# The inner recurrence on dense 32x32 squares, all token tiles through each stage together

## The chip, the cores and the metric

The kernel is one program on one core of a Trainium2 chip. A run is judged by its device time in microseconds (us), the median of several executions. One further execution was recorded by the hardware profiler, and every row below comes from that one.

## What is computed

One block of a perceiver: cross attention, then an attention block whose inner part is a recurrence over tokens, then a gated network with block-quantised weights. The change touches only the recurrence. Cut to it, with 512 tokens, 16 heads, 32 elements a head:

```
def _ttt_linear(x, wq, wk, wv, wo, lr_scale):
    q = (x @ wq.T).reshape(B, T, H, D)          # k, v likewise
    eff_lr = INNER_LR * lr_scale                # one rate for each head
    def step(W, qkv_t):                         # W: one 32x32 state for each head
        q_t, k_t, v_t = qkv_t
        out_t = einsum('bhij,bhj->bhi', W, q_t)
        err = einsum('bhij,bhj->bhi', W, k_t) - v_t
        W = W - eff_lr * einsum('bhi,bhj->bhij', err, k_t)
        return (W, out_t)
    W0 = zeros((B, H, D, D))
    _, outs = scan(step, W0, (qT, kT, vT))
    return outs @ wo.T
```

## The kernel before, in words

The program runs its stages one after another, each in a block that all engines enter and leave together: keys and maxima, attention weights (`weigh`), `project` (which makes `t.q_fm`, `t.k_fm` and `t.vk`), `ttt_recurrence`, `ttt_output_mlp`, `ffn`. Within a block each engine has its own list of instructions in a written order, and semaphores tie the lists together.

`ttt_recurrence` (L973) does not step token by token. The 512 tokens are four token tiles (`TT`) of 128, and each of those is four chunks (`NC`) of 32 tokens. Within a chunk, the 32 dependent steps of a head are the inverse of a 32x32 triangular matrix; between chunks, the 32x32 state of a head is carried. Of the 16 heads, four (`HF`) share a group of 128 features, and there are `FT` = 4 groups.

The matrices of 16 heads are kept as 128x128 squares: `kk`, `gm`, `x`, `y`, `tt`, `bm` hold, for one token tile, four groups of four squares of 128x128 (`quad`, L983), and of each square only the four 32x32 blocks on the diagonal (one for each chunk) are not zero. Masks (`t.up1`, `t.upper`, `t.level`) clear the rest. The list of PE (TensorE) for one token tile is:

- products of all tokens with all heads (L1022, L1024), from `k_bd` and `q_bd`, which VectorE (DVE) fills with masked columns at L1157;
- the inverse, by four doublings (`NL` = 4 levels): the transpose of `y` (L1036), evicted by ScalarE (ACT) as `x` (L1130); `bm` times `y` (L1043), evicted as `tt` (L1133); `x` times `tt` (L1051), which DVE subtracts from `y` (L1193);
- the inverse times values and keys (L1058), the transpose of `z` (L1063), the matrices that carry a state over a chunk (`mT`, `pm`, L1071, L1075), with masks in their eviction (L1209, L1212);
- the chain over four chunks: next state (L1090; on DVE L1220 and L1223), and the products of the state with `zT` and with `q` (L1097, L1101), then the products within a chunk (L1113) and the sum into `t.o_ttt` (L1231).

The four token tiles go through this list one after the other. All products are in full fp32. The code's line for such a product makes two pairs of instructions on PE: a weight load (LDWEIGHTS, engine PEld in the rows) and a matmul. In rows, a form such as 128*32 says that the array's part in use has 128 rows and 32 columns.

Of the kernel before, what the change touches and what calls it, by code (L numbers as in the profile page):

```python
# [5 lines left out]
ALU = mybir.AluOpType  # L6
# [6 lines left out]
P = 128  # L13
N = 512
# [958 lines left out]
def ttt_recurrence(nc, t, dram):  # L973
# [4 lines left out]


    with ExitStack() as ctx:  # L980
        sb = lambda name, shape: ctx.enter_context(nc.sbuf_tensor(name, shape, F32))
        sem = lambda name: t.semaphores.enter_context(nc.semaphore(name))
# [3 lines left out]
        k_eta = sb("k_eta", [P, D])  # L986
# [5 lines left out]
        pm = sb("pm", [P, NC, FT * P])  # L992
        w = sb("w_state", [P, NC + 1, FT * P])
        u = sb("u", [P, D])
        o1 = sb("o1", [P, D])
        lo = ctx.enter_context(nc.psum_tensor("tr_lo", [P, 4, 512], F32))
        up = ctx.enter_context(nc.psum_tensor("tr_up", [P, 4, 512], F32))
        S_ = {n: sem(f"tr_{n}") for n in (
            "bd", "kk_full", "kk_out", "kq_full", "gm_out", "y1", "b_lvl", "t_full", "t_out", "d_full", "y_out",
            "xT_full", "x_out", "kq_out", "uz_full", "u0_out", "z_out", "zT_full", "zT_out", "k_eta", "kz", "m_full", "w_base", "m_out",  # L1000
            "p_full", "p_out", "w_full", "w_out", "zw_full", "u_out", "qw_full", "o1_out", "in_full", "in_out", "w_carry", "tmpy")}
        ident4 = t.ident[:].unsqueeze(1).broadcast_to([P, 4, P])
        four = lambda ap: ap.rearrange("p (h d) -> p h d", h=4)
        spread = lambda tile: tile[:].unsqueeze(1).broadcast_to([P, 4, P])
        NL = len(LEVELS)
        block = ctx.enter_context(nc.Block())
# [6 lines left out]
        def _(pe):  # L1013
            wait = lambda s, v: pe.wait_ge(S_[s], v) if v else None
            for tok in range(TT):
                s = slice(tok * P, (tok + 1) * P)

                for f in range(FT):
                    wait("bd", 2 * HF * (FT * tok + f + 1))
                    if tok:  # L1020
                        wait("in_out", 4 * tok)
                    pe.matmul(lo[:, f, :], t.k_fm[:, f, s], k_bd[:, f, :], start=True, stop=True)\  # L1022
                      .then_inc(S_["kk_full"], 1)
                    pe.matmul(up[:, f, :], t.k_fm[:, f, s], q_bd[:, f, :], start=True, stop=True)\  # L1024
                      .then_inc(S_["kq_full"], 1)
                for n in range(NL):

                    for f in range(FT):
                        if n == 0:
                            wait("y1", tok * FT + f + 1)  # L1030
                            wait("kk_out", tok * FT + f + 1)
                        else:
                            wait("y_out", (tok * NL + n - 1) * FT + f + 1)
                        for h in range(HF):
                            r = slice(h * P, (h + 1) * P)
                            mm = pe.transpose(lo[:, f, r], y[:, f, r], t.ident[:])  # L1036
                        mm.then_inc(S_["xT_full"], 1)
                    for f in range(FT):
                        wait("b_lvl", (tok * NL + n) * FT + f + 1)
                        wait("x_out", (tok * NL + n) * FT + f + 1)  # L1040
                        for h in range(HF):
                            r = slice(h * P, (h + 1) * P)
                            mm = pe.matmul(lo[:, f, r], bm[:, f, r], y[:, f, r], start=True, stop=True)  # L1043
                        mm.then_inc(S_["t_full"], 1)
                    for f in range(FT):
                        wait("t_out", (tok * NL + n) * FT + f + 1)
                        if n == 0:
                            wait("kq_out", tok * FT + f + 1)
                        for h in range(HF):
                            r = slice(h * P, (h + 1) * P)  # L1050
                            mm = pe.matmul(up[:, f, r], x[:, f, r], tt[:, f, r], start=True, stop=True)  # L1051
                        mm.then_inc(S_["d_full"], 1)

                for f in range(FT):
                    wait("y_out", (tok * NL + NL - 1) * FT + f + 1)
                    for h in range(HF):
                        n = f * HF + h
                        mm = pe.matmul(lo[:, f, h * P:h * P + 2 * TD], y[:, f, h * P:(h + 1) * P], t.vk[:, tok, n, :],  # L1058
                                       start=True, stop=True)
                    mm.then_inc(S_["uz_full"], 1)  # L1060
# [651 lines left out]
```

## Time and profile before

| | |
|---|---|
| time, median of 3 runs | 2342.22 us (2341.18 to 2344.03) |
| the profiled execution's own time | 2341.38 us |
| its span, first to last instruction | 2339.6 us |
| mean granted TensorE clock | 0.982 |
| PE matmuls busy | 2235.0 us |
| PE weight loads busy | 1588.2 us |
| DVE busy | 1815.1 us |
| ACT busy | 916.0 us |

Busy times overlap between engines, and matmuls overlap each other, so that a busy PE is not PE at its peak. The profiled execution is 1.8 us longer than its span and 0.8 us shorter than the median.

### The profile page before, as it was taken

The numbers are of one execution on the slowest core, as the hardware profiler recorded it, in microseconds if no ns is written. First come the engines' busy times: TensorE is split into PE (matmuls) and PEld (weight loads), VectorE is DVE, ScalarE is ACT, GpSimd is POOL, SyncE is SP. The second block draws the span as 40 slices with busy tenths as digits, with TensorE's granted clock in tenths as the row PEclk, the third lists the DMA queues.
The fourth block names the chain that finished last, engine by engine and source line by source line (L and its number), as shares of the span: only waits on it lengthen the run. The fifth ranks groups of instructions, "written<-read, shape, count | busy, mean of one in ns | idle before, by whom it ended". The sixth has DMA issues, their size and how long they took to land. (4 is left out here: it accounts for less than half of the span.)

```text
span 2339.6 us, 38349 instructions
## 1 busy us (share of the span) xinstructions
PE 2235.0 (96%) x15560; PEld 1588.2 (68%) x15560; DVE 1815.1 (78%) x2359; ACT 916.0 (39%) x1305; POOL 428.4 (18%) x404
## 2 busy tenths in 40 slices
PE   5999999999998999999999999999989999979887
PEld 4888888888884555555555555555477889868676
DVE  4899999999998887877778787878746767662676
ACT  3323333233334455455455455545424232423321
POOL 0555555554533100000000000000030000024000
PEclk9999999999998999999999999999999999989898
DMA  6656566565545433343444333443220000070100
GB/s 162 190 190 202 195 195 202 190 207 180 177 158 196 128 121 120 124 126 118 126 119 120 121 125 118 127 123 119 66 68 19 1 1 1 1 252 5 50 1 18
DMA packets 152847, 278.56 MB, mean 119 GB/s; under 512 B 16224, under 2 KB 28512, under 8 KB 152672
## 3 DMA queue, kind: packets, MB, share of 16 engines
q1 hardware_dynamic: 152672, 276.11, 37.5%
q8 instruction: 124, 2.03, 0.4%
q14 instruction: 51, 0.42, 0.1%
HBM read 165.69 MB, written 110.36 MB: 118 GB/s over the span
## 5 line engine op out<-in xcount | busy, mean ns | idle before, releaser
L528 DVE TENSOR_TENSOR sums<-sums,probs 128x1024 f32<-128x1024 f32 x496 | 607.2, 1225 | 174.6 <-ACT probs L561 174.3
L561 ACT ACTIVATE probs<-sc 128x1024 f32<-128x1024 f32 x512 | 488.3, 1028 | 452.0 <-PE sc L587 452.0
L327 DVE TENSOR_REDUCE maxima<-sc 128x2 f32<-128x1024 f32 x512 | 598.0, 1225 | 51.6 <-PE sc L366 51.6
L384 PE MATMUL work_k<-ctxT,wkv 64*128 64x512 f32 x2304 | 612.0, 390 | 3.8 <-ACT ctxT L334 3.8
L386 PE MATMUL work_v<-wkv,ctxT 64*128 64x512 f32 x2304 | 612.0, 390 | 0.0
L386 PEld LDWEIGHTS work_v<-wkv,ctxT 64*128 64x128 f32 x2304 | 425.8, 185 | 79.5
L599 PE MATMUL po<-probs,v 128*64 128x512 f32 x2048 | 467.5, 598 | 0.0
L384 PEld LDWEIGHTS work_k<-ctxT,wkv 64*128 64x128 f32 x2304 | 425.8, 185 | 6.3 <-ACT ctxT L334 5.4
L584 PE MATMUL sc<-q,k_hi 64*128 64x512 f32 x2048 | 419.4, 407 | 0.7 <-ACT max_rows L554 0.7
L599 PEld LDWEIGHTS po<-probs,v 128*64 128x64 f32 x2048 | 135.7, 136 | 267.1 <-issue 196.5
L584 PEld LDWEIGHTS sc<-q,k_hi 64*128 64x128 f32 x2048 | 192.1, 185 | 145.0 <-issue 102.2
L342 ACT ACTIVATE k_hi<-work_k 128x512 fp32r<-128x512 f32 x128 | 76.7, 599 | 444.3 <-PE work_k L384 444.3
L310 POOL TENSOR_TENSOR k_lo<-k_out,k_hi 128x512 fp32r<-128x512 f32 x128 | 164.9, 1288 | 361.8 <-ACT k_out L345 361.8
L366 PE MATMUL sc<-k_hi,q 64*128 64x512 f32 x1024 | 204.5, 389 | 2.1 <-DVE maxima L327 1.6
L587 PE MATMUL sc<-max_rows,pick 64*128 64x512 f32 x1024 | 202.8, 392 | 0.0
L584 PE MATMUL sc<-q,k_lo 64*128 64x512 f32 x1024 | 201.9, 392 | 0.0
L840 POOL TENSOR_TENSOR twvT<-tw_raw,twvT 128x1024 fp32r<-128x1024 f32 x2 | 4.9, 2462 | 936.3 <-ACT twvT L848 936.3
L301 POOL TENSOR_TENSOR ctxT<-ctx_raw,ctxT 128x512 fp32r<-128x512 f32 x90 | 116.7, 1297 | 7.2
L366 PEld LDWEIGHTS sc<-k_hi,q 64*128 64x128 f32 x1024 | 99.7, 185 | 21.5 <-DVE maxima L327 2.6
L587 PEld LDWEIGHTS sc<-max_rows,pick 64*128 64x128 f32 x1024 | 95.5, 184 | 23.6
L584 PEld LDWEIGHTS sc<-q,k_lo 64*128 64x128 f32 x1024 | 97.1, 186 | 17.2
L350 ACT ACTIVATE v_out<-work_v 128x512 f32<-128x512 f32 x128 | 77.6, 606 | 0.0
(235 smaller groups left out, 2354.5 us busy)
## 6 DMA issues: line engine op xcount, KB each, us to landing
keys_hi<-k_hi SPq DMA_DIRECT2D x128, 256.0 KB, 2.0
keys_lo<-k_lo SPq DMA_DIRECT2D x128, 256.0 KB, 2.4
values<-v_out SPq DMA_DIRECT2D x32, 1024.0 KB, 4.8
k_hi<-keys_hi SPq DMA_DIRECT2D x128, 256.0 KB, 2.7
k_lo<-keys_lo SPq DMA_DIRECT2D x128, 256.0 KB, 3.0
v<-values SPq DMA_DIRECT2D x128, 256.0 KB, 2.7
ctx_raw<-in_ctx SPq DMA_DIRECT2D x32, 768.0 KB, 9.6
w_raw<-in_L_attn_w SPq DMA_DIRECT2D x8, 1024.0 KB, 13.1
```

What stands on the lines that cost most here:

```text
L301: pool.tensor_tensor(ctxT[:, j % 2, 1, c], t.ctx_raw[:, j % 2, c], f32(ctxT[:, j % 2, 0, c]), ALU.subtract)\
L310: pool.tensor_tensor(k_lo[:, pair % KEY_SLOTS, :], k_out[:, pair % 2, :], f32(k_hi[:, pair % KEY_SLOTS, :]), ALU.subtract).then_inc(k_lo_d ...
L327: dve.tensor_reduce(t.maxima[:, j, qt, :, g], sc[:, m % 2], AX.X, ALU.max).then_inc(sc_free, 1)
L350: act.activation(v_out[:, half, :, kt, :], work_v[:, pair % 2, :].rearrange("p (g d) -> p g d", d=P), ACT.Copy).then_inc(v_free, 1)
L366: mm = pe.matmul(sc[:, m % 2, h, :], t.q[r, 0, g, qt * P:(qt + 1) * P], k_hi[r, pair % KEY_SLOTS, :], start=True, stop=True)
L384: k = pe.matmul(work_k[:, pair % 2, :], t.wkv[upper, a, c, g * P:(g + 1) * P], ctxT[upper, j % 2, b, c, :], start=first, stop=last)
L386: v = pe.matmul(work_v[:, pair % 2, :], ctxT[lower, j % 2, b, c, kt * P:(kt + 1) * P], t.wkv[lower, a, c, half * 512:(half + 1) * 512], st ...
L528: dve.tensor_tensor(s, s, probs[:, i % PS], ALU.add).then_inc(sum_dve, 1)
L561: act.activation(probs[:, i % PS], sc[:, i % SS], ACT.Exp, scale=SCALE).then_inc(p_done, 1)
L584: pe.matmul(sc[:, i % SS, h, :], w[r, pair % KS, s], t.q[r, a, g, :], start=(n == 0), stop=False)
L587: mm = pe.matmul(sc[:, i % SS, h, :], pick[r, g, :], rows[r, :], start=False, stop=True)
L599: mm = pe.matmul(po[heads_of(h), :], v[:, pair % VS, kt, heads_of(h)], probs[:, i % PS, h, :], start=(n == 0), stop=(n == PER - 1))
```

## The change

Inside `ttt_recurrence` everything but the mathematics is written anew; nothing outside it changes.

- A 32x32 block of a head and a chunk is stored densely: for a token tile, `kk`, `gm`, `x`, `y`, `tt`, `bm` are 128 partitions (four chunks of 32 tokens) by 512 columns (16 heads of 32), a quarter of the elements of before. `k_bd`, `q_bd`, `kz` and `tmp` are gone; `k_rate` is `k_fm` times the rate.
- Every product is a 32x32 matmul (32x64 for values and keys) on the tile of the array that its partitions give: chunk c or head h picks the rows, the output's partitions pick the columns. `squares` goes through the four tiles on the diagonal in turn, the other products through four row groups in turn.
- The transpose of `y` moves from PE and ACT to one DVE transpose of 32x32 blocks for each token tile and level. The transposes of `z` stay on PE.
- All four token tiles go through each stage together: products, then level by level, then values, chunk products, and then one chain of 16 state steps, in which outputs of earlier steps are put between the state's products.
- ACT evicts a token tile with one instruction of 512 elements for each of `kk`, `gm`, `tt` (each level), `z`, `u0`, `zT`, `zw`, `o1`, and for the `mT` and `pm` of two token tiles; DVE takes the other two.

```diff
--- before.py
+++ after.py
@@ -975,34 +975,42 @@
...
-        quad = lambda name: sb(name, [P, FT, HF * P])
-        k_bd, q_bd, kk, gm, x, y, tt, bm, tmp = (
-            quad(n) for n in ("k_bd", "q_bd", "kk", "gm", "x_inv", "y_inv", "t_lvl", "b_lvl", "tmp_lvl"))
-        kz = sb("kz", [P, NC, D])
-        u0 = sb("u0", [P, FT, P])
-        z = sb("z", [P, FT, P])
-        zT = sb("zT", [P, FT, P])
-        mT = sb("mT", [P, NC, FT * P])
...
+        by_token = lambda name: sb(name, [P, TT, D])
+        kk, gm, x, y, tt, bm = (by_token(n) for n in ("kk", "gm", "x_inv", "y_inv", "t_lvl", "b_lvl"))
+        k_eta, u0, z, zT = (by_token(n) for n in ("k_eta", "u0", "z", "zT"))
+        k_rate = sb("k_rate", [P, FT, N])
+        mT, pm = (sb(n, [P, TT, NC, P]) for n in ("mT", "pm"))
+        STEPS = TT * NC
+        w = sb("w_state", [P, STEPS, P])
+        u, o1, zw = x, kk, bm
+        own_mask = sb("own_masks", [P, 3 + NL, CH])
+        SAME, UP1, UPPER, LEVEL = 0, 1, 2, 3
+        ps = ctx.enter_context(nc.psum_tensor("tr_ps", [P, 8, 512], F32))
...
+        part = lambda i: slice(i * CH, (i + 1) * CH)
+        head = lambda f, h: slice((f * HF + h) * TD, (f * HF + h + 1) * TD)
+        heads = lambda ap: ap.rearrange("p (n d) -> p n d", d=TD)
+        by_row = lambda ap: ap.rearrange("p (f h d) -> p h f d", h=HF, d=TD)
+        banks = lambda b, off: ps[:, b:b + HF, off:off + P].rearrange("p b (f d) -> p b f d", d=TD)
+        for_all = lambda m: own_mask[:, m, :].unsqueeze(1).broadcast_to([P, TH, CH])
+        pair_bank = lambda tok: HF * (tok // 2)
+        pair_off = lambda tok: 2 * P * (tok % 2)
+        uz_bank = lambda tok: 2 * (tok % 2)
+        in_bank = lambda tok: 1 + tok % 2
...
         def _(pe):
+            def head_products(tok):
+                for f in range(FT):
+                    for kind, right in enumerate((t.k_fm, t.q_fm)):
+                        for c in range(NC):
+                            s = slice(tok * P + c * CH, tok * P + (c + 1) * CH)
+                            for h in range(HF):
+                                o = pair_off(tok) + kind * P + f * TD
+                                mm = pe.matmul(ps[part(c), pair_bank(tok) + h, o:o + CH], k_rate[part(h), f, s], right[part(h), f, s],
+                                               start=True, stop=True)
+                mm.then_inc(kk_full, 1)
+
+            def squares(bank, left, right, tok):
+                for f in range(FT):
+                    for h in range(HF):
+                        n = head(f, h)
+                        for c in range(NC):
+                            mm = pe.matmul(ps[part(c), bank, n], left[part(c), tok, n], right[part(c), tok, n], start=True, stop=True)
+                return mm
+            def values(tok):
+                pe.wait_ge(y_out, (NL - 1) * TT + tok + 1)
+                if tok >= 2:
+                    pe.wait_ge(u0_out, tok - 1)
...
+                for n in range(TH):
+                    b, o = uz_bank(tok) + n // (TH // 2), (n % (TH // 2)) * 2 * TD
+                    for c in range(NC):
+                        mm = pe.matmul(ps[part(c), b, o:o + 2 * TD], y[part(c), tok, n * TD:(n + 1) * TD], t.vk[part(c), tok, n, :],
+                                       start=True, stop=True)
+                mm.then_inc(uz_full, 1)
...
+            def chunk_products(tok):
+                pe.wait_ge(k_eta_done, tok + 1)
+                for kind, (left, right) in enumerate(((z, k_eta), (k_eta, u0))):
+                    for f in range(FT):
+                        o = pair_off(tok) + kind * P + f * TD
+                        for h in range(HF):
+                            n = head(f, h)
+                            for c in range(NC):
+                                mm = pe.matmul(ps[part(h), pair_bank(tok) + c, o:o + TD], left[part(c), tok, n], right[part(c), tok, n],
+                                               start=True, stop=True)
+                mm.then_inc(mp_full, 1)
...
+                for c in chunks:
+                    s = tok * NC + c
+                    for f in range(FT):
+                        for kind in range(2):
+                            o = kind * P + f * TD
+                            for h in range(HF):
+                                left = t.q_fm[part(h), f, tok * P + c * CH:tok * P + (c + 1) * CH] if kind else \
+                                    zT[part(h), tok, f * P + c * CH:f * P + (c + 1) * CH]
+                                mm = pe.matmul(ps[part(c), TT + h, o:o + TD], left, w[part(h), s, f * TD:(f + 1) * TD],
+                                               start=True, stop=True)
+                if NC - 1 in chunks:
+                    mm.then_inc(zq_full, 1)
+            def inside(tok):
+                pe.wait_ge(u_out, tok + 1)
+                pe.wait_ge(gm_done, tok + 1)
+                if tok >= 2:
+                    pe.wait_ge(in_out, tok - 1)
+                squares(in_bank(tok), gm, u, tok).then_inc(in_full, 1)
+
+            pe.wait_ge(k_rate_done, FT)
             for tok in range(TT):
+                head_products(tok)
+            for n in range(NL):
+                for tok in range(TT):
+                    pe.wait_ge(b_done, n * TT + tok + 1)
+                    if n == 0:
+                        pe.wait_ge(y1_done, tok + 1)
+                        pe.wait_ge(kk_out, 2)
+                        pe.wait_ge(kq_out, 2)
+                    else:
+                        pe.wait_ge(y_out, (n - 1) * TT + tok + 1)
+                    squares(tok, bm, y, tok).then_inc(t_full, 1)
+                for tok in range(TT):
+                    pe.wait_ge(t_out, n * TT + tok + 1)
+                    pe.wait_ge(x_done, n * TT + tok + 1)
+                    if n == 0:
+                        pe.wait_ge(kk_out, TT)
+                        pe.wait_ge(kq_out, TT)
+                    squares(TT + tok, x, tt, tok).then_inc(d_full, 1)
+            for tok in range(TT):
+                values(tok)
+                if tok:
+                    turn_z(tok - 1)
+            turn_z(TT - 1)
+            pe.wait_ge(u0_out, TT)
+            for tok in range(TT):
+                if tok == 2:
+                    pe.wait_ge(zT_out, TT)
+                chunk_products(tok)
+            pe.wait_ge(w_zero, 1)
+            for s in range(STEPS):
+                tok, c = divmod(s, NC)
+                if s == 0:
+                    pe.wait_ge(m_out, 2)
+                    pe.wait_ge(p_out, 2)
+                else:
+                    pe.wait_ge(w_out, s)
+                if c == 0 and tok >= 2:
+                    pe.wait_ge(m_out_act, tok - 1)
+                if s < STEPS - 1:
+                    o = (s % NC) * P
                     for f in range(FT):
                         for h in range(HF):
+                            mm = pe.matmul(ps[part(h), 0, o + f * TD:o + (f + 1) * TD], mT[part(h), tok, c, f * TD:(f + 1) * TD],
+                                           w[part(h), s, f * TD:(f + 1) * TD], start=True, stop=True)
+                    mm.then_inc(w_full, 1)
+                if c:
+                    from_state(tok, *((c - 1,) if c < NC - 1 else (c - 1, c)))
+                if tok and c == 2:
+                    inside(tok - 1)
+            inside(TT - 1)
...
         @block.scalar
         def _(act):
             for tok in range(TT):
+                act.wait_ge(kk_full, 2 * (tok // 2) + 2)
+                act.activation(by_row(kk[:, tok, :]), banks(pair_bank(tok), pair_off(tok)), ACT.Copy).then_inc(kk_out, 1)
+                act.activation(by_row(gm[:, tok, :]), banks(pair_bank(tok), pair_off(tok) + P), ACT.Copy).then_inc(kq_out, 1)
+            for n in range(NL):
+                for tok in range(TT):
+                    act.wait_ge(t_full, n * TT + tok + 1)
+                    if n:
+                        act.wait_ge(d_full, (n - 1) * TT + tok + 1)
+                    act.activation(tt[:, tok, :], ps[:, tok, :], ACT.Copy).then_inc(t_out, 1)
...
         @block.vector
         def _(dve):
+            for f in range(FT):
+                dve.tensor_scalar(k_rate[:, f, :], t.k_fm[:, f, :], t.eta_col[:, f:f + 1], None, ALU.mult).then_inc(k_rate_done, 1)
+            dve.memset(w[:, 0, :], 0.0).then_inc(w_zero, 1)
+            masks_of = (t.ident, t.up1, t.upper, *t.level)
+            for m, mask in enumerate(masks_of):
+                dve.tensor_reduce(own_mask[:, m, :], mask[:].rearrange("p (c j) -> p j c", c=NC), AX.X, ALU.add).then_inc(mask_done, 1)
+            dve.wait_ge(mask_done, len(masks_of))
+            def level_squares(n, tok):
+                if n:
+                    dve.wait_ge(t_full, (n - 1) * TT + tok + 1)
+                dve.tensor_tensor(heads(bm[:, tok, :]), heads(kk[:, tok, :]), for_all(LEVEL + n), ALU.mult).then_inc(b_done, 1)
+            def turned(tok):
+                dve.transpose(x[:, tok, :], y[:, tok, :]).then_inc(x_done, 1)
+            for tok in range(TT):
+                dve.wait_ge(kk_out, tok + 1)
+                dve.tensor_tensor(heads(tt[:, tok, :]), heads(kk[:, tok, :]), for_all(UP1), ALU.mult).then_inc(tmp_done, 1)
+                level_squares(0, tok)
+                dve.wait_ge(tmp_done, tok + 1)
+                dve.tensor_tensor(heads(y[:, tok, :]), for_all(SAME), heads(tt[:, tok, :]), ALU.subtract).then_inc(y1_done, 1)
+                dve.wait_ge(y1_done, tok + 1)
+                turned(tok)
+            for n in range(NL):
+                if n + 1 < NL:
+                    for tok in range(TT):
+                        level_squares(n + 1, tok)
+                for tok in range(TT + 1):
+                    if tok < TT:
+                        dve.wait_ge(d_full, n * TT + tok + 1)
+                        dve.tensor_tensor(y[:, tok, :], y[:, tok, :], ps[:, TT + tok, :], ALU.subtract).then_inc(y_out, 1)
+                    if tok and n + 1 < NL:
+                        dve.wait_ge(y_out, n * TT + tok)
+                        turned(tok - 1)
+                if n == 0:
+                    for tok in range(TT):
+                        dve.wait_ge(kq_out, tok + 1)
+                        dve.tensor_tensor(heads(gm[:, tok, :]), heads(gm[:, tok, :]), for_all(UPPER), ALU.mult).then_inc(gm_done, 1)
+                if n == 1:
+                    for tok in range(TT):
+                        dve.tensor_tensor(heads(k_eta[:, tok, :]), t.vk[:, tok, :, TD:2 * TD],
+                                          t.eta_row[:].unsqueeze(2).broadcast_to([P, TH, TD]), ALU.mult).then_inc(k_eta_done, 1)
+            dve.wait_ge(mp_full, 2)
+            for tok in range(2):
+                b, o = pair_bank(tok), pair_off(tok)
+                dve.tensor_copy(mT[:, tok], ps[:, b:b + NC, o:o + P]).then_inc(m_out, 1)
+                dve.tensor_copy(pm[:, tok], ps[:, b:b + NC, o + P:o + 2 * P]).then_inc(p_out, 1)
             def own_u(tok):
+                dve.wait_ge(zw_out, tok + 1)
+                dve.tensor_tensor(u[:, tok, :], u0[:, tok, :], zw[:, tok, :], ALU.subtract).then_inc(u_out, 1)
+            def outputs(tok):
+                dve.wait_ge(in_full, tok + 1)
+                dve.wait_ge(o1_out, tok + 1)
+                dve.tensor_tensor(t.o_ttt[:, tok, :], ps[:, in_bank(tok), :], o1[:, tok, :], ALU.add).then_inc(in_out, 1)
+            dve.wait_ge(w_zero, 1)
+            dve.wait_ge(p_out, 2)
+            for s in range(STEPS - 1):
+                tok, c = divmod(s, NC)
+                if s:
+                    dve.wait_ge(w_out, s)
+                if tok >= 2 and c == 0:
+                    dve.wait_ge(p_out_act, tok - 1)
+                dve.tensor_tensor(pm[:, tok, c, :], pm[:, tok, c, :], w[:, s, :], ALU.add).then_inc(w_base, 1)
+                if tok and c == 1:
+                    own_u(tok - 1)
+                dve.wait_ge(w_base, s + 1)
+                dve.wait_ge(w_full, s + 1)
+                dve.tensor_tensor(w[:, s + 1, :], pm[:, tok, c, :], state(s), ALU.subtract).then_inc(w_out, 1)
+                if tok >= 2 and c == 0:
+                    outputs(tok - 2)
+            own_u(TT - 1)
+            outputs(TT - 2)
+            outputs(TT - 1)
```

## Rows read from the trace of the kernel before

**Rows 1.** The page, its head and its busy times by engine.
```profile
span 2339.6 us, 38349 instructions
PE 2235.0 (96%) x15560; PEld 1588.2 (68%) x15560; DVE 1815.1 (78%) x2359; ACT 916.0 (39%) x1305; POOL 428.4 (18%) x404
```

**Rows 2.** Busy time by stretch: the recurrence's four token tiles; columns as headed.
```profile
core 0: us, PE busy (x) PEld busy (x) DVE busy (x) ACT busy (x) POOL busy (x), PEclk, DMA share, GB/s
1844.50:1916.70 72.20, 69.77 (x564) 63.58 (x564) 52.05 (x103) 24.93 (x50) 0.00 (x0) 1.00 0.00 1
...
sum 294.80, PE 282.09 PEld 255.41 DVE 208.98 ACT 99.72 POOL 0.00; mean PE 70.52 PEld 63.85 DVE 52.24 ACT 24.93 POOL 0.00
```

**Rows 3.** Instruction groups in the recurrence: count, busy us, mean ns, idle before.
```profile
L1043 PE MATMUL tr_lo<-y_inv,b_lvl 128*128 128x128 f32 x512 | 60.2, 276 | 0.0
...
L1193 DVE TENSOR_TENSOR y_inv<-y_inv,tr_up 128x512 f32<-128x512 f32 x64 | 44.0, 688 | 28.2 <-PE tr_up L1051 28.2
...
L1133 ACT ACTIVATE t_lvl<-tr_lo 128x512 f32<-128x512 f32 x64 | 38.3, 599 | 15.8 <-PE tr_lo L1043 14.1
...
L1202 DVE TENSOR_SCALAR kz<-k_eta,quarter 128x512 f32<-128x512 f32 x16 | 6.7, 481 | 0.1
...
L1231 DVE TENSOR_TENSOR o_ttt<-tr_lo,o 128x128 f32<-128x128 f32 x16 | 4.6, 289 | 6.0 <-PE tr_lo L1113 6.0
...
L1226 DVE COPY w_state<-w_state 128x512 f32<-128x512 f32 x4 | 1.7, 428 | 0.4
```

**Rows 4.** Instructions in time order around one state step: start, us, instruction.
```profile
1829.20 1.13 PE L1090 MATMUL tr_lo<-w_state,mT 128*128 128x128 f32 x8 [0.83 <-issue]
...
1830.44 0.69 DVE L1223 TENSOR_TENSOR w_state<-pm,tr_lo 128x512 f32<-128x512 f32 x1 [0.74 <-PE tr_lo L1090]
...
1831.16 1.04 PE L1101 MATMUL tr_up<-w_state,q_fm 128*32 128x128 f32 x8
```

**Rows 5.** Time order where two columns of tiles meet.
```profile
1837.51 0.14 PEld L1097 LDWEIGHTS tr_up<-w_state,zT 128*32 128x32 f32 x2
1837.51 0.30 PE L1097 MATMUL tr_up<-w_state,zT 128*32 128x128 f32 x1
1837.61 0.27 PE L1101 MATMUL tr_up<-w_state,q_fm 128*32 128x128 f32 x1
1837.61 0.11 PEld L1101 LDWEIGHTS tr_up<-w_state,q_fm 128*32 128x32 f32 x1
1837.64 0.27 PE L1097 MATMUL tr_up<-w_state,zT 128*32 128x128 f32 x1
...
1837.72 0.27 PE L1101 MATMUL tr_up<-w_state,q_fm 128*32 128x128 f32 x1
```

**Rows 6.** Time order in the keys stage: two row halves of the array.
```profile
400.16 0.39 PE L386 MATMUL work_v<-wkv,ctxT 64*128 64x512 f32 x1
...
400.17 0.39 PE L384 MATMUL work_k<-ctxT,wkv 64*128 64x512 f32 x1
...
400.38 0.39 PE L386 MATMUL work_v<-wkv,ctxT 64*128 64x512 f32 x1
```

**Rows 7.** The page's DMA queues: packets, MB, share of 16 engines' span.
```profile
q8 instruction: 124, 2.03, 0.4%
q14 instruction: 51, 0.42, 0.1%
```

**Rows 8.** Time order at the recurrence's start.
```profile
1766.91 0.48 DVE L1151 MEMSET w_state<- 128x512 f32 x1 [0.46 <-PEq L783]
...
1769.32 2.07 PE L1022 MATMUL tr_lo<-k_bd,k_fm 128*128 128x512 f32 x2 [4.08 <-DVE q_bd L1157]
```

**Rows 9.** Busy time by stretch, columns as in rows 2: granted clock.
```profile
1769.30:1775.30 6.00, 5.98 (x7) 2.52 (x8) 6.00 (x24) 1.05 (x2) 0.00 (x0) 0.50 0.36 139
...
2082.50:2092.80 10.30, 5.07 (x15) 3.75 (x16) 8.79 (x15) 4.09 (x7) 3.73 (x3) 0.50 1.05 387
```

**Rows 10.** Time order at the recurrence's end.
```profile
2060.87 0.29 DVE L1231 TENSOR_TENSOR o_ttt<-tr_lo,o 128x128 f32<-128x128 f32 x1 [0.60 <-PE tr_lo L1113]
```

More of the change, by code:

```diff
@@ L990, in ttt_recurrence @@
-        zT = sb("zT", [P, FT, P])
-        mT = sb("mT", [P, NC, FT * P])
[L992 to L1001, printed above, removed]
@@ new lines, in ttt_recurrence @@
+        k_rate = sb("k_rate", [P, FT, N])
[3 more added lines that the diff above has]
+        u, o1, zw = x, kk, bm
+        NL = len(LEVELS)
+        own_mask = sb("own_masks", [P, 3 + NL, CH])
+        SAME, UP1, UPPER, LEVEL = 0, 1, 2, 3
+        ps = ctx.enter_context(nc.psum_tensor("tr_ps", [P, 8, 512], F32))
+        k_rate_done, mask_done = sem("k_rate"), sem("masks")
+        kk_full, kk_out, kq_out, tmp_done, y1_done = (sem(n) for n in ("kk_full", "kk_out", "kq_out", "tmp", "y1"))
@@ new lines, in ttt_recurrence @@
+        b_done, t_full, t_out, x_done, d_full, y_out = (sem(n) for n in ("b_lvl", "t_full", "t_out", "x_done", "d_full", "y_out"))
+        gm_done, k_eta_done = sem("gm"), sem("k_eta")
+        uz_full, u0_out, z_out, zT_full, zT_out = (sem(n) for n in ("uz_full", "u0_out", "z_out", "zT_full", "zT_out"))
+        mp_full, m_out, p_out, m_out_act, p_out_act = (sem(n) for n in ("mp_full", "m_out", "p_out", "m_out_act", "p_out_act"))
+        w_zero, w_full, w_base, w_out = sem("w_zero"), sem("w_full"), sem("w_base"), sem("w_out")
@@ new lines, in _ @@
+            act.wait_ge(zT_full, TT)
+            act.activation(zT[:, TT - 1, :], ps[:, 2 * TT - 1, :], ACT.Copy).then_inc(zT_out, 1)
+            for tok in range(2, TT):
+                act.wait_ge(mp_full, TT)
+                b, o = pair_bank(tok), pair_off(tok)
+                act.activation(mT[:, tok], ps[:, b:b + NC, o:o + P], ACT.Copy).then_inc(m_out_act, 1)
+                act.activation(pm[:, tok], ps[:, b:b + NC, o + P:o + 2 * P], ACT.Copy).then_inc(p_out_act, 1)
+            for tok in range(TT):
+                act.wait_ge(zq_full, tok + 1)
+                act.activation(by_row(zw[:, tok, :]), banks(TT, 0), ACT.Copy).then_inc(zw_out, 1)
+                act.activation(by_row(o1[:, tok, :]), banks(TT, P), ACT.Copy).then_inc(o1_out, 1)
@@ L1161, in level_squares @@
-            def level_squares(tok, n):
-                for f in range(FT):
-                    if n:
-                        wait("t_full", (tok * NL + n - 1) * FT + f + 1)
-                    dve.tensor_tensor(four(bm[:, f, :]), four(kk[:, f, :]), spread(t.level[n]), ALU.mult)\
-                       .then_inc(S_["b_lvl"], 1)
-            def own_u(tok):
-                wait("zw_full", (tok + 1) * NC)
-                dve.tensor_tensor(u[:], u0[:].rearrange("p f n -> p (f n)"), up[:, 0, :], ALU.subtract)\
-                   .then_inc(S_["u_out"], 1)
@@ new lines, in _ @@
+            for f in range(FT):
+                dve.tensor_scalar(k_rate[:, f, :], t.k_fm[:, f, :], t.eta_col[:, f:f + 1], None, ALU.mult).then_inc(k_rate_done, 1)
[4 more added lines that the diff above has]
+            dve.wait_ge(mask_done, len(masks_of))
```

216 lines of the change are left out of this document (29 added, 187 removed).

## The prediction

> **What bounds the kernel now.** I read the page first: PE is busy for 2235 of 2339.6 us [rows 1]. Next come the stretches of the one function that changes: its four token tiles take 294.8 us, PE is busy in 282.1 of them, and the granted clock is full in a middle tile [rows 2]. So PE sets the time there, DVE (209.0) and ACT (99.7) follow it, and no transfer takes part (DMA share 0.00). The groups by line say why [rows 3]: DVE waits on L1051's matmuls before each subtraction from `y`, ACT on those of L1043, and the matmuls wait for nothing (idle 0.0). Each is 128 columns on the whole array: 60.2 us for 512 is 118 ns each. PE's list is long, not blocked, so the question is what the new list costs PE, and whether DVE, ACT or the order takes over.
>
> **The new list of PE.** Products in the code, all token tiles: head products 4x128 = 512; `squares` in the inverse 4 levels x 2 x 4 tiles x 64 = 2048; values 256; chunk products 512; state 15x16 = 240; from the state 16x32 = 512; inside 256. Together 4336, besides 16 transposes. Each is two pairs of load and matmul, as before (256 products of L1043 are 512 matmuls [rows 3]): 8672 pairs, against 4x564 = 2256 now [rows 2]. Break-even lies where nearly four new pairs cost what one costs now.
>
> **The price of a pair.** No row shows a 32x32 tile; I work from neighbours. L1101 streams 128 columns through a 128x32 tile: eight starts in 1.04 us less the last one's 0.27 are seven gaps of 0.110 us, 0.86 ns a column [rows 4]. 32 columns are 27.5, with the few ns between starts 29 ns. The load hides beside it: two loads of 32 columns take 0.14 us where one takes 0.11, so they follow 0.03 us apart [rows 5]. A pair thus costs 29 ns if one tile works at a time. Two tiles do work at once: L1097 (another column of tiles) starts at 1837.51 and 1837.64 between L1101's starts at 1837.61 and 1837.72, both keeping their own pace [rows 5]. Two row halves do too: starts 0.01 us apart, the next 0.22 later, so 2x512 columns pass in the time of 512 [rows 6]. That makes 14.6 ns a pair; four diagonal tiles would make 7.3. The instructions must also be fetched: 2.45 MB over 38349 are 64 B each [rows 1, 7]; q8 with 2.03 MB in 124 packets can only be PE's, 256 instructions a packet, and 0.4% of 16 engines' span is 150 us, 1.2 us a packet: 4.7 ns an instruction, 9.4 ns a pair if packets follow one by one. Between two at a time (14.6) and the fetch (9.4) I take 2.5 tiles at once, 11.6 ns. The bounds are 7.3 below and, above, the densest mixture in the rows: from 1837.51 to 1837.64 about six instructions start, 23 ns each, 47 a pair [rows 5].
>
> The rows show starts on two tiles 0.01 us apart [rows 6]. The Trainium skill ("TensorE: Matmul & The Clock Gate", Part 1) has a rule against the change: from start to start of matmuls it never takes less than about 25 ns, however few columns stream. If that holds for all tiles together, the pair costs at least 25 ns in place of 11.6 and the time below becomes an estimated 2276; if for each tile alone, it lies under the 29 ns and changes nothing. [Rows 6] speak for the second, though with long streams.
>
> **The other engines.** A DVE operation of 512 columns is 0.69 us, with one scalar operand 0.48, 128 columns 0.29; ACT 0.60 [rows 3]. The 32x32 transpose is in no row: between a copy (0.43) and a two-operand form (0.69), I take 0.60, nearer the second. DVE then has in a level 4 masks + 4 subtractions + 4 transposes = 7.9 us (two levels 10.7, with `gm` or `k_eta`), below PE's 1024 pairs = 11.9: hidden, and the bound if a pair costs less than about 9 ns. All of DVE comes to some 65 us, ACT's 48 evictions to 29; both fall far below 209 and 100.
>
> **The sum along the path,** from the block's first work at 1766.9 [rows 8]:
> 1. `k_rate`, 4x0.48, then PE at 1769.0 (before: 1769.3). PE stood idle, and the granted clock is 0.50 until 1775.3 [rows 9], so pairs cost double: 272 by then, the other 240 of the first 512 take 2.8 us: 1778.1.
> 2. ACT's first copy, 0.7; DVE's preparation of four token tiles, each 3x0.69 + 0.60 and 0.2 of waits on itself, 11.4, less the last transpose and its wait, 0.8: 1789.4.
> 3. The rest of level 0: 128 + 512 pairs, 7.4: 1796.8. ACT's evictions run beside it.
> 4. Three levels of 11.9: 1832.4.
> 5. Values: 512 pairs with 64 columns, 22 ns: 11.3; z transposes 16x0.11 = 1.7; the last eviction 1.5: 1846.9.
> 6. Chunk products: 1024 pairs, 11.9: 1858.8. DVE's four copies for the first two tiles lie under the last two.
> 7. The state chain. Today a step goes from PE at 1829.20 to DVE at 1830.44: the last matmul's start, its 0.28, 0.1 of handover [rows 4]. New: 0.37 for 32 pairs + 0.28 + 0.1 + 0.29 (DVE) + 0.1 = 1.14 us. PE's own work in a step, 0.37 + 0.74 (64 pairs from the state), fits beside that; the third step of a tile adds `inside` (1.49), the fourth a second chunk (0.74). That is 5.3, 6.7, 6.7 and 6.4 us, with 1.9 for DVE's `own_u` and `outputs`: 27.0, so 1885.8.
> 8. Tail: ACT 0.6, DVE 0.69, `inside` 1.5, DVE 0.69, handovers 0.8: 1890.1.
>
> Today the last sum ends at 2060.87 + 0.29 = 2061.2 [rows 10]. The gain is 171 us. Against the profiled execution's own 2341.4 that gives 2170.3, against the median, 0.8 longer, 2171. The next block starts from the same kind of handover; its loads start as much earlier and meet no other transfer. Of the pairs some 7800 lie on the path, so each ns of price is 7.8 us; parity is at 171/7.8 + 11.6 = 33.5 ns.
>
> **Rivals.**
> - *Four tiles at once* (7.3 ns). For it: [rows 5, 6] show no loss with two. Against: the fetch's 9.4 unless packets overlap. PE gains 4.3 x 7.8 = 34, the levels then follow DVE and give 8 back: 2145.
> - *Half clock.* Where PE works with gaps the grant falls: 0.50 while it is busy for 5.07 of 10.3 us [rows 9]. Should it stay at 0.50 (1.2 of 2.4 GHz) through the new stage, a pair costs 23.2: +90, 2261. Against: in the recurrence now, with PE busy in 69.8 of 72.2 us, the grant is 1.00 [rows 2], and the new PE would work as steadily in the levels.
> - *One tile at a time.* If a tile's second load and matmul must pass before the next tile's begin, the price is 29.2: +137, 2308. Against: the overlap of [rows 5], where L1097 starts with three matmuls of L1101 still to come; but the next tile is four instructions away, the fourth twelve, and nothing shows how far PE looks ahead. The Trainium skill's rule of 25 ns ("TensorE: Matmul & The Clock Gate", Part 1), read for all tiles together, is this rival.
> - *Instruction supply* (the other sign). PE's sequencer must hand over 17344 instructions. Should it keep the 23 ns of the mixture in [rows 5], a pair costs 47: +273, 2444. It decides for slower from 33.5 ns a pair, 16.8 an instruction. For it: no stretch in the rows runs denser for long; a pair every 110 ns is the rule [rows 4]. Against: that pace is the 128 columns' own, and in [rows 6] two matmuls start within 0.01 us.
>
> The Trainium skill ("Runtime: NRT & Kernel Launch", Instruction fetch mechanics) speaks of an issue floor of about 20 cycles an instruction; at the 1.2 GHz that its page "TensorE: Matmul & The Clock Gate" (Part 1) gives for PE's sequencer this is an estimated 17 ns, almost exactly parity, so about 2342. The starts 0.01 us apart in [rows 6] are against it, if they are not just a queue emptying; it is one reason for the last rival's chance.
>
> **How the numbers follow.** Forecast (9 to 17 ns, 2151 to 2213) 0.48; four at once 0.17; half clock 0.12; one at a time 0.13; supply 0.10, of which 0.02 ends near no change. A measurement of this kernel tells about 0.2% (4.7 us) from no change. Faster: 0.48 + 0.17 + 0.12 + 0.13 = 0.90; same 0.02; slower 0.08. The predicted time is the forecast's, 2171. The range takes in four at once with 10 us for the guessed transposes and handovers, 2135, and one at a time with as much above, 2320; supply is left out, 1 in 10.
>
> **What would show it.** Right: the recurrence lasts 100 to 145 us; `squares` start in bursts of 8 to 17 ns a pair with matmuls of several tiles inside 29 ns; in the levels DVE waits for PE; the state step is near 1.14 us. Wrong: a pace near 29 ns (one tile), a grant of 0.50 across the levels, gaps on PE that no semaphore explains (supply), or DVE without idle time in the levels (four at once; or a transpose dearer than 0.69). A DVE transpose of 1.2 us would add 4x0.6 in the preparation and put the levels on DVE.

## The result and the profile after

The changed kernel takes 2303.66 us (median of 4 runs, 2300.2 to 2310.16) against 2341.97 of the kernel before: ratio 0.984, interval 0.981 to 0.987, 38 us faster. The forecast was 2171. The range holds the time and the direction is right, but of a forecast gain of 171 us only 38 came. The profiled execution took 2310.16, the longest of the four. Three executions of kernels further down, one of wide_merged_lift and two of best_all, took 81 to 84 us more than the others of their kernel, at a lower mean granted clock; the medians leave them out.

The page of the changed kernel, head, busy times and the two instruction queues (beside [rows 1, 7]):

```profile
span 2308.4 us, 50684 instructions
PE 2086.2 (90%) x21992; PEld 1453.2 (63%) x21992; DVE 1666.9 (72%) x2064; ACT 842.4 (36%) x1153; POOL 423.7 (18%) x404
...
q8 instruction: 174, 2.85, 0.5%
q14 instruction: 47, 0.39, 0.1%
```

Busy time by stretch, the whole recurrence (columns as in [rows 2]):

```profile
1769.40:2030.40 261.00, 131.36 (x8688) 120.57 (x8688) 60.65 (x118) 26.39 (x48) 0.00 (x0) 0.54 0.03 8
```

From DVE's first instruction to its last the recurrence lasts 261.0 us (1769.4 to 2030.4); before it was 294.2 (1766.9 [rows 8] to 2061.2 [rows 10]). It is 33 us shorter, but begins 2.5 us later in this execution. No engine is busy for more than about half of it: PE for 131, DVE for 61, ACT for 26. So a busy share names no bound here; the groups of instructions in this stretch say what each engine waits for (columns as in [rows 3]):

```profile
L1038 PE MATMUL tr_ps<-t_lvl,x_inv 32*32 32x32 f32 x2048 | 32.6, 237 | 32.3 <-issue 30.3 <-DVE x_inv L1203 1.9
L1038 PE MATMUL tr_ps<-y_inv,b_lvl 32*32 32x32 f32 x2048 | 32.5, 237 | 29.2 <-issue 29.2
...
L1029 PE MATMUL tr_ps<-k_fm,k_rate 32*32 32x32 f32 x512 | 10.9, 245 | 20.0 <-issue 16.7 <-DVE k_rate L1190 3.3
...
L1220 DVE TENSOR_TENSOR y_inv<-y_inv,tr_ps 128x512 f32<-128x512 f32 x16 | 11.0, 687 | 64.0 <-PE tr_ps L1038 64.0
...
L1203 DVE STREAM_TRANSPOSE x_inv<-y_inv 128x512 f32<-128x512 f32 x16 | 11.0, 699 | 0.1
...
L1260 DVE TENSOR_TENSOR w_state<-pm,tr_ps 128x128 f32<-128x128 f32 x15 | 4.3, 286 | 46.5 <-PE tr_ps L1144 46.5
...
L1164 ACT ACTIVATE t_lvl<-tr_ps 128x512 f32<-128x512 f32 x16 | 9.6, 597 | 98.1 <-PE tr_ps L1038 98.1
```

DVE and ACT wait for PE. PE waits for "issue", which is no semaphore: nothing that the profile shows of another engine ends those gaps. How long PE waited so in all `squares` (those of `inside` included; line and releaser, then us in total, times, longest):

```profile
PE tr_ps L1038 <- issue: 65.2, 36, 2.1
```

PE's timeline in a level shows their form (start, length from the first start to the last end, instruction, count, idle time before):

```profile
1858.96 1.87 PE L1038 MATMUL tr_ps<-t_lvl,x_inv 32*32 32x32 f32 x123 [1.71 <-issue]
1860.60 0.24 PE L1038 MATMUL tr_ps<-y_inv,b_lvl 32*32 32x32 f32 x2
1860.63 0.24 PE L1038 MATMUL tr_ps<-t_lvl,x_inv 32*32 32x32 f32 x2
1860.65 0.24 PE L1038 MATMUL tr_ps<-y_inv,b_lvl 32*32 32x32 f32 x1
1862.26 1.93 PE L1038 MATMUL tr_ps<-y_inv,b_lvl 32*32 32x32 f32 x127 [1.38 <-issue]
1866.12 1.93 PE L1038 MATMUL tr_ps<-y_inv,b_lvl 32*32 32x32 f32 x128 [1.93 <-issue]
1869.97 1.93 PE L1038 MATMUL tr_ps<-y_inv,b_lvl 32*32 32x32 f32 x127 [1.93 <-issue]
```

123 + 2 + 2 + 1 = 128 matmuls, then 127, 128 and 127 (some records are missing): with their loads, PE works in bursts of 256 instructions, one packet of q8 (2.85 MB over 174). The packets recorded on q8 beside them (start and length in us, read from the single records of the trace):

```
burst starts   1858.96        1862.26        1866.12        1869.97
packet         1860.07 +0.93  1863.38 +1.44  1867.26 +1.43  1871.10 +1.46
```

Each packet starts 1.11 to 1.14 us after a burst has begun, lasts 0.9 to 1.5 us, and the next burst begins 1.26 to 1.30 us after its end, whether the packet was short or long. So each burst waits for the packet before it. No two packets overlap in the recurrence, and from one burst to the next 3.3 to 3.9 us pass. This is called the fetch theory below: PE waits for blocks of 256 instructions. Against it stands the clock theory: the granted clock of 0.50, at which a stream takes twice as long, sets the time. From 1773.82 to 2029.47 us 68 packets start, 3.82 us apart: 14.9 ns an instruction, 29.8 ns a pair. 68 x 3.82 = 260 us is the whole recurrence.

Inside a burst the products run as hoped: 127 starts in 1.93 - 0.24 = 1.69 us are 13.3 ns a pair, at a granted clock of 0.50. In the trace's single records four matmuls on four diagonal tiles start 7 ns apart, and each of the next four 53 ns after the one before it on its tile.

### The profile page after: what moved, and what is told of

The parts are those of the page before. It is cut to its first block and busy times, and to the rows that moved or that the text cites. A ratio compares the mean times of both kernels' runs of the same rounds, so it can differ in the third digit from the quotient of the medians.

```text
span 2308.4 us, 50684 instructions
## 1 busy us (share of the span) xinstructions
PE 2086.2 (90%) x21992; PEld 1453.2 (63%) x21992; DVE 1666.9 (72%) x2064; ACT 842.4 (36%) x1153; POOL 423.7 (18%) x404
## 3 DMA queue, kind: packets, MB, share of 16 engines
q8 instruction: 174, 2.85, 0.5%
```

## The experiments

Every time is a median of 3 to 10 runs, every ratio against the kernel before, run on the same chip (2341.8 to 2343.4 us). Diffs are against the changed kernel.

**Fewer and more instructions.** merged_heads multiplies `k_rate` with keys and queries in one product of 64 columns; doubled_t computes the level's first squares twice.

```diff
-for kind, right in enumerate((t.k_fm, t.q_fm)):
-    ... pe.matmul(ps[part(c), pair_bank(tok) + h, o:o + CH], k_rate[part(h), f, s], right[part(h), f, s])
+both = ps[part(c), pair_bank(tok) + h, o:o + 2 * P].rearrange(...)[:, :, f, :]
+pe.matmul(both, k_rate[part(h), f, s], t.kq_fm[part(h), :, f, s])
```
```diff
+squares(tok, bm, y, tok)
 squares(tok, bm, y, tok).then_inc(t_full, 1)
```

> The k and q products of a head share their weight load: one matmul of 64 columns in place of two of 32. PE gets 1024 instructions fewer for the same columns. Fetch theory (PE waits for packets of 256 instructions, one round trip of some 3.74 us each): four packets fewer, 15 us, so about 2289. Clock theory (the new stage is slow because the granted clock is 0.50 and a tile's stream costs double): the streams are the same, so no gain beyond some 5 us of loads, 2299 to 2304.

> Each product of bm and y is computed twice, the second over the first; 4096 instructions more, nothing else changes. Fetch theory: 16 packets more at 3.74 us, +60 us, about 2363. Theory that PE's own pace sets the time (a pair takes some 13.5 ns inside a burst): 2048 pairs, +28 us, about 2331.

merged_heads: 2286.22 us, 0.976 (0.975 to 0.978). doubled_t: 2357.38, 1.007 (1.005 to 1.008), slower than the kernel before. q8 carries 170 and 190 packets in place of 174. The pages of merged_heads and of doubled_t:

```profile
q8 instruction: 170, 2.79, 0.5%
```
```profile
q8 instruction: 190, 3.11, 0.6%
```

So 20 blocks lie between the two and 71.2 us: 3.56 a block, where packets start 3.67 us apart in both. (Against the changed kernel, whose own runs lie up to 10 us apart, it is 17.4 us for 4 blocks and 53.7 for 16.) The columns streamed are the same in merged_heads as before it; only the instructions are fewer. The fetch theory holds in both.

**The clock.** filler puts two dummy products of 512 columns on the whole array ahead of each group of squares; their results are overwritten.

```diff
 def squares(bank, left, right, tok):
+    for f in range(2):
+        pe.matmul(ps[:, bank, :], t.ident[:], t.k_fm[:, f, :], start=True, stop=True)
```

> Ahead of each group of 64 squares PE computes two products of 128x512 that are overwritten: 288 instructions more, but 1.7 us of streaming in each stretch of 256 instructions, to lift the granted clock. Fetch theory: the clock rises and the time does not fall, +4 us for the instructions and up to +12 where the filler runs at half clock, 2304 to 2320. Clock theory: with the clock granted the levels' pairs cost half, 40 us or more less, at most 2265. If the clock does not rise the run tells nothing.

2313.14 us, 0.988 (0.986 to 0.989). Busy time of 100 us of levels, the changed kernel:

```profile
1820.00:1920.00 100.00, 51.01 (x3315) 47.47 (x3314) 26.42 (x41) 7.17 (x12) 0.00 (x0) 0.50 0.02 4
```

and filler:

```profile
1820.00:1920.00 100.00, 88.15 (x3562) 51.90 (x3562) 27.79 (x43) 7.17 (x12) 0.00 (x0) 1.00 0.02 5
```

The granted clock went from 0.50 to 1.00, and 3562 matmuls, dummies included, passed where 3315 did: twice the clock, 7% more instructions. The time alone would not decide it, as the dummy products cost time too; the pace does. Packets start 3.7 us apart in this stretch, 3.8 in the changed kernel. The half clock was real, and no bound.

**Do waits add to the fetch?** one_tile runs all four levels of one token tile, then those of the next; ACT's and DVE's lists follow that order.

```diff
-for n in range(NL):
-    for tok in range(TT):
-        ... squares(tok, bm, y, tok) ...
-    for tok in range(TT):
-        ... squares(TT + tok, x, tt, tok) ...
+for tok in range(TT):
+    for n in range(NL):
+        ... squares(tok, bm, y, tok) ...
+        ... squares(TT + tok, x, tt, tok) ...
```

> The levels run one token tile after the other (all four levels of tile 0, then of tile 1), with the same instructions; the rest is as in the changed kernel. Each of 16 level steps then shows its waits: the copy on ScalarE (0.60 us), the subtraction and the turning on VectorE (0.69 and 0.70 us) and the passing of signals. Fetch theory, if blocks go on being fetched while TensorE waits for a semaphore: no change, 2298 to 2312 us, since 256 instructions of a step take 3.7 us to fetch and 1.3 to 2.6 us to run. Rival, the waits add to the fetch (a block is asked for only when the one before has run): 16 x 1.3 to 2 us more, 2325 to 2340 us.

2304.06 us, 0.984 (0.982 to 0.985): no change against the changed kernel. What PE waited for in the recurrence (us in total, times, longest):

```profile
PE tr_ps L1038 <- issue: 35.7, 36, 1.9
...
PE tr_ps L1038 <- DVE y_inv L1218: 10.6, 12, 0.9
PE tr_ps L1038 <- ACT t_lvl L1164: 10.4, 15, 0.7
```

The waits for semaphores, 21 us, took the place of time in which PE waited for blocks anyway (65 us for "issue" in the changed kernel). So taking all token tiles through each level together brought nothing that the fetch did not take back.

**Wider products.** wide_left lays two chunks' left factors block-diagonally, 64x64, and halves the level products. ACT writes the second form of `x`, the mask that makes `bm` gets twice the columns.

```diff
+def wide_squares(bank, left, right, tok):
...
+            for c in range(2):
+                r = slice(c * 2 * CH, (c + 1) * 2 * CH)
+                mm = pe.matmul(ps[r, bank, head(f, h)], left[r, tok, n].rearrange("p j d -> p (j d)"), right[r, tok, head(f, h)],
+                               start=True, stop=True)
...
-squares(tok, bm, y, tok).then_inc(t_full, 1)
+wide_squares(tok, bm, y, tok).then_inc(t_full, 1)
...
-squares(TT + tok, x, tt, tok).then_inc(d_full, 1)
+wide_squares(TT + tok, x2, tt, tok).then_inc(d_full, 1)
```

> In the four levels the left factor of each product holds the squares of two chunks on a diagonal of 64x64, the right factor and the result stay dense: half the matmuls, with twice the columns to load. 4096 instructions fewer. ScalarE makes the second left factor with two copies per token tile, VectorE masks 1024 columns in place of 512. Fetch theory: 16 packets fewer, -60 us, about 2244, if PE is then busy enough for the full clock. Clock theory: the load of 64 columns doubles a pair's price at 0.50, so no gain, about 2300 or more.

2291.46 us, 0.979 (0.977 to 0.980): 12 us, not 60. The fetch theory's number failed. wide_left's levels, by stretch:

```profile
1804.00:1912.00 108.00, 108.00 (x2063) 107.94 (x2065) 39.62 (x51) 28.18 (x46) 0.00 (x0) 0.50 0.01 3
```

PE is now busy throughout: 52 ns a pair at a granted clock of 0.50. The fetch (29) had become the lesser price, and PE's own time at this clock the bound. Whether the clock or the wider tile makes the 52, the next run tries: wide_lift adds filler's two dummy products to this kernel's level groups.

> As wide_left (level products with a 64-row block-diagonal left factor), with two dummy 128x512 products (two passes each) ahead of each of the 32 groups of level products; their results are overwritten. Theory A: wide_left was held by the granted clock, its 64 loads and products a group taking 53 ns each at 0.50. If the dummy products lift the clock to 1.0, a group takes 64 x 26.7 ns + 4 x 0.213 us = 2.56 us instead of 3.41, 32 groups 82 us instead of 109: about 2264 us (2256 to 2275), mean clock over 0.95. Theory B: the 53 ns is a price of the wider tiles or of the row mask work on VectorE, not of the clock: the dummy work is added, 0.85 us a group, 2305 to 2320 us.

2309.24 us, 0.986 (0.984 to 0.987): theory B's number, but the timeline, at a granted clock of 1.00 here, says otherwise:

```profile
1847.23 1.98 PE L1048 MATMUL tr_ps<-k_fm,ident 128*128 128x512 f32 x4
1849.14 2.05 PE L1054 MATMUL tr_ps<-t_lvl,x_two 64*64 64x32 f32 x64
1851.13 1.98 PE L1048 MATMUL tr_ps<-k_fm,ident 128*128 128x512 f32 x4
```

The 64 products fell from 3.4 to 2.0 us a group, so the clock was their price (theory A); but the dummy work cost 1.9 us where 0.85 was taken, more than the 1.4 that it gave back. wide_merged_lift has one dummy product and merged_heads; best_lift one of 256 columns, merged_heads and state_wide (below).

> wide_left and merged_heads together, with one dummy 128x512 product (two passes) ahead of each group of level products. If one dummy product is enough to keep the granted clock at 1.0, a group takes 64 x 26.7 ns + 0.43 us = 2.13 us, just over its 132 instructions by fetch (1.93 us): 32 groups 68 us instead of 109, and 17 us less for the head products: about 2233 us (2225 to 2245). If the clock stays at 0.50, the dummy product costs 0.85 us a group: about 2301 us.

> wide_left, merged_heads and state_wide together, with one dummy product of 256 columns ahead of each group of level products (wide_merged_lift had 512 columns, 2.95 us a group). If that is enough to keep the clock at 1.0, a group takes 64 x 29.2 ns + 0.43 us + about 0.25 us of filling and emptying = 2.55 us, 32 groups 82 us instead of 92 in wide_merged_lift, and the state products give their 10: about 2245 us (2238 to 2255). If the clock stays at 0.50, 64 x 53 ns + 0.5 us = 3.9 us a group, 125 us: about 2285 us.

wide_merged_lift: 2264.65 us, 0.967 (0.965 to 0.969); best_lift: 2308.38, 0.985 (0.984 to 0.987). Both expectations missed. A stretch of levels, wide_merged_lift:

```profile
1800.00:1880.00 80.00, 80.00 (x1756) 59.22 (x1752) 31.39 (x42) 22.14 (x36) 0.00 (x0) 1.00 0.01 3
```

and best_lift:

```profile
1800.00:1900.00 100.00, 100.00 (x1405) 84.75 (x1406) 31.82 (x42) 17.68 (x29) 0.00 (x0) 0.50 0.01 2
```

Groups of 66 matmuls take 3.0 us in the first (2.13 expected) and 4.7 in the second (3.9). In these two traces the clock is full with 512 dummy columns and half with 256, though PE is busy throughout in both: PE's being busy did not bring the full clock.

**Wide and narrow side by side.** mixed uses the wide form for every second head; best_mixed adds merged_heads and state_wide.

```diff
+if h % 2:
+    for c in range(NC):
+        mm = pe.matmul(ps[part(c), bank, head(f, h)], left[part(c), tok, n, c % 2], right[part(c), tok, head(f, h)],
+                       start=True, stop=True)
+    continue
```

> In the level products every second head uses the 64-row block-diagonal left factor (two wide products) and the others stay at four 32x32 products. Theory, a group takes the longer of its fetch (14.6 ns an instruction) and its products' own time at the granted clock of 0.50: 192 instructions are 2.8 us, the products 32 x 53 ns + 64 x about 13 ns = 2.5 us, so the fetch sets it: 32 groups 90 us, against about 109 in wide_left (products, 3.4 us) and 120 in the changed kernel (fetch, 3.7 us): 2268 to 2280 us. Rival, narrow and wide products do not run beside each other, or the masks and copies of the wide form set the time: 2288 to 2300 us, no better than wide_left.

> mixed, merged_heads and state_wide together. If they act on different stretches, the gains add: 2272 - 17 - 10 = about 2245 us (2238 to 2258). If mixed gains nothing over wide_left: about 2265 us.

mixed: 2338.8 us, 0.998 (0.997 to 0.999); best_mixed: 2314.05, 0.988 (0.987 to 0.990). Both theories priced mixed too low, by 39 us and more, and best_mixed with it; the step from mixed to best_mixed, 24.8 us, is near the 27 that were expected to add. The timeline of mixed:

```profile
1849.72 0.33 PE L1052 MATMUL tr_ps<-y_inv,b_lvl 32*32 32x32 f32 x8
1849.98 0.42 PE L1057 MATMUL tr_ps<-y_inv,b_lvl 64*64 64x32 f32 x4
1850.34 0.33 PE L1052 MATMUL tr_ps<-y_inv,b_lvl 32*32 32x32 f32 x8
```

Eight narrow and four wide take 0.62 us, where 8 x 13.3 + 4 x 53 ns are 0.32: the two changes of tile shape cost the other 0.30, some 0.15 us each. In the single records the first wide matmul starts 0.17 us after the last narrow one, and the next narrow one 0.22 us after the last wide one, at a granted clock of 0.50. No mask or copy held PE up; it is busy throughout the levels:

```profile
1804.00:1960.00 156.00, 156.00 (x3135) 124.08 (x3135) 38.97 (x50) 28.17 (x46) 0.00 (x0) 0.50 0.01 3
```

The 256 such rounds (32 groups of 8) make 159 us, against 109 in wide_left: +50, and +47 were measured.

**The products with the state.** state_wide takes four heads at once; DVE spreads the state block-diagonally once a step.

```diff
-for h in range(HF):
...
-    mm = pe.matmul(ps[part(c), TT + h, o:o + TD], left, w[part(h), s, f * TD:(f + 1) * TD],
-                   start=True, stop=True)
...
+mm = pe.matmul(ps[part(c), TT + kind, f * P:(f + 1) * P], left, w_bd[:, s % NC, f * P:(f + 1) * P],
+               start=True, stop=True)
...
+def by_head(s):
...
+    dve.tensor_tensor(w_bd[:, s % NC, :].rearrange("p (f h d) -> p f h d", h=HF, d=TD),
...
```

> The products that read the state (L1090) take the four heads of a 128-row tile at once, with the state spread block-diagonally by one VectorE instruction a step: 128 products instead of 512, 1536 instructions (six fetched blocks) fewer. Fetch theory: 6 x 3.7 = 22 us less than the changed kernel: 2276 to 2288 us. Rival, the state step's own chain (state product, subtraction, next step) sets this stage: no gain, 2298 to 2310 us.

2293.49 us, 0.979 (0.978 to 0.981): 10 us, between the two. Its timeline around two state steps:

```profile
1970.56 0.29 DVE L1266 TENSOR_TENSOR w_state<-pm,tr_ps 128x128 f32<-128x128 f32 x1 [3.34 <-PE tr_ps L1144]
...
1972.21 0.45 PE L1144 MATMUL tr_ps<-w_state,mT 32*32 32x32 f32 x32
...
1972.81 0.29 DVE L1266 TENSOR_TENSOR w_state<-pm,tr_ps 128x128 f32<-128x128 f32 x1 [1.03 <-PE tr_ps L1144]
...
1975.80 0.45 PE L1144 MATMUL tr_ps<-w_state,mT 32*32 32x32 f32 x32
```

Here PE has work without a pause between two state products (3.6 us with two chunks' products in between), and DVE waits for it: the fetch gave way to PE's own 128-column products. The chain of the rival ends last only in the first step of each token tile, where no such products stand; PE's waits for it (us in total, times, longest):

```profile
PE tr_ps L1144 <- DVE w_state L1266: 3.4, 4, 1.0
```

**The best version.** best_all is wide_merged_lift with state_wide.

> wide_merged_lift (one dummy product of 512 columns a group) and state_wide together. In best_lift, with 256 columns, the granted clock stayed at 0.50 in the level products; with 512 it was 1.0 in wide_merged_lift. If the state products' gain (10 us in state_wide) adds to wide_merged_lift's 2265: 2255 us (2248 to 2260). If the fetch and the state step's chain there leave nothing: 2262 to 2268 us.

2252.28 us, 0.961 (0.959 to 0.963), inside the range expected: faster than either kernel, 51 us below the changed one. The gain is not safe. The trace of best_all is of an execution of 2333.46 us, and in its levels the same dummy product of 512 columns did not bring the full clock:

```profile
1800.00:1900.00 100.00, 100.00 (x1189) 71.84 (x1188) 27.34 (x35) 16.45 (x27) 0.00 (x0) 0.50 0.01 2
```

Groups of 66 matmuls take 5.6 us here, against 3.0 in the trace of wide_merged_lift. What made the difference no run shows.

## Why the prediction failed

- *The list of PE* held: 8672 pairs and 16 transposes are the 8688 matmuls of the stretch.
- *The price of a pair* is the step that failed, in the sentence on the fetch: "4.7 ns an instruction, 9.4 ns a pair if packets follow one by one". The length of a packet was right (1.2 us forecast, 1.16 the mean). But packets do not follow one another: a packet starts 1.1 us after the block before it has begun to run, and PE starts on the new block 1.3 us after the packet's end. The fetch costs 3.82 us a block, 29.8 ns a pair, in place of 9.4; the price taken was 11.6. Put into the prediction's own sum, 171 - 7.8 x (29.8 - 11.6) = 29 us; the recurrence became 33 shorter. With the 3.67 us of merged_heads and doubled_t it is 38, and the medians differ by 38. That it comes out so near is in part luck: of the sum's other terms, some 33 us beside the pairs, most now pass while a block is on its way, and the some 870 pairs that it left off the path cost 26 us in their place. In the recurrence of the kernel before, q8's packets start 9.9 to 22 us apart, so nothing of this trip was to be seen.
- *Four tiles at once* is what the array does (starts 7 ns apart), but the fetch's price, named there as what speaks against it, made it worthless.
- *Half clock* came true, against the argument that PE would work steadily; by filler it was no bound here. In wide_left, with half the level products, it became one.
- *One tile at a time* gave 2308, nearly the time measured, by a mechanism that the bursts refute. Its sign, a pace near 29 ns, was there too (29.8 on average), and so were two signs of the forecast: bursts of 13.3 ns a pair, and DVE waiting for PE. Only the gaps in PE's timeline told them apart.
- *Instruction supply* had the mechanism, in another form: not a sequencer that hands over one instruction in 23 ns, but blocks that come late. Its turning point, 16.8 ns an instruction, was useful: 14.9 lies just on the fast side. doubled_t pays no more for an instruction, and is slower than the kernel before only because it has 4096 more of them.
- *The other engines* were right: DVE 60.7 us (65 forecast), ACT 26.4 (29). The transpose costs 0.70, not 0.60, hidden as expected. The state step of 1.14 us came true where nothing else stands in it, in the first step of the first two token tiles:

```profile
1973.60 0.29 DVE L1260 TENSOR_TENSOR w_state<-pm,tr_ps 128x128 f32<-128x128 f32 x1 [13.50 <-PE tr_ps L1144]
1974.73 0.29 DVE L1260 TENSOR_TENSOR w_state<-pm,tr_ps 128x128 f32<-128x128 f32 x1 [0.52 <-PE tr_ps L1144]
```

The second step comes 1.13 us after the first. With DVE's `outputs` between them it is 1.6; all others take 2.2 to 7.0 us, in which L1260 waits for PE.
- The Trainium skill's floor of 25 ns from start to start ("TensorE: Matmul & The Clock Gate", Part 1) does not bind tiles together: starts are 7 ns apart here. The Trainium skill's page "Runtime: NRT & Kernel Launch" (Instruction fetch mechanics) has an engine fetch blocks of 256 instructions while the current ones run, mostly hidden behind the issue of each. The block's size agrees, the hiding does not: in a burst a pair takes 13.3 ns, 6.7 an instruction, and PE then stands for 1.4 to 1.9 us.

What stays open: the round trip itself was measured, not what makes its 1.1 and 1.3 us. Whether it would be shorter with instructions placed elsewhere was not tried.

## What to carry to other kernels

Price small products by instructions before columns: count loads and matmuls, divide by 256, multiply by the some 3.7 us of a block that these runs show, and compare that with the array's own time; the longer one is the first estimate of the stage. An average pace does not tell which it is; look at the timeline. Gaps on PE with "issue" behind them and 256 instructions between two of them were this limit here, and fewer instructions helped: merge products that share a left factor first, and widen tiles only as far as the array's time at the clock then granted allows. Do not count on dummy work for the clock: the same product of 512 columns went with the full clock in one trace and with the half in another. An overlap bought for an engine that waits for its instructions was worth nothing (one_tile).

## What was not expected of the hardware

- A change between 32x32 and 64x64 tiles cost some 0.15 us each time at half clock (mixed).
- PE can be busy throughout at a granted clock of 0.50 (wide_left, 108 us; best_lift, 100 us); with one dummy product of 512 columns ahead of each group of 64 wide matmuls it was 1.00 in the trace of wide_merged_lift and 0.50 in that of best_all, with one of 256 columns 0.50 (best_lift).
- A 64x64 pair with 32 columns took 52 to 53 ns at half clock with two tiles at work, a 32x32 pair 13 with four: four times the time for twice the outputs of a product.
